# Router scores reduced on GpSimd instead of TensorE, rows of x in another order, and the first graph's loads on two queues

## The diff under test

The scores are summed over the partitions by a `tensor_reduce` of GpSimd into `score_sums`, and the two score matmuls go. `share_out` moves from the first step of run 1 to the third, `choose` from the second to the fifth, and ScalarE waits for the shares before it overwrites their buffer. Partition p of a block of x now holds rows 8p to 8p + 7 (four for each half) in one transfer, so that the transposes of adj pick every eighth column. For the first graph, the loads of adj and x are spread over the queues of SyncE, ScalarE and GpSimd in another order, and VectorE prepares steps 0 and 1 ahead of the later half of adj. `take_lo` and `sum_blocks` are the two halves of the former `prepare`.

```diff
     x_rows = x.rearrange("b (c p) (i h) -> b c p i h", p=P, i=2)
-    x_blocks = x.rearrange("b (j c r) (i h) -> b i j r c h", j=QUADS, r=QUADRANT, i=2)
+    x_blocks = x.rearrange("b (p j c) (i h) -> b i j p c h", p=P, j=2, i=2)
     w_blocks = expert_w.rearrange("e (j t p) (i k) -> e i j p t k", j=2, p=P, i=2)
...
         shares = sb("shares", [P, SCORES])
-        scores = sb("scores", [1, SCORES])
+        scores, score_sums = sb("scores", [1, SCORES]), sb("score_sums", [1, SCORES])
         best = sb("best", [1, 8])
...
-        p_first_scores = acc[1][0:1, HC - 1, 0:SCORES]
-        p_scores = acc[0][0:1, HC - 1, 0:SCORES]
         p_gb = acc[0][:, 0, 0:GB]
...
         adj_first_in = [sem(f"adj_first_in{n}") for n in range(C - RAWS)]
+        adj_late_in = [sem(f"adj_late_in{n}") for n in range(C - HC)]
         adj_turned = sem("adj_turned")
...
         def l_landed(b, run):
-            return b * 80 + (64 if run == 0 else 80)
+            return b * 32 + (16 if run == 0 else 32)
...
         def load_x_block(queue, n, b):
-            i, half = n // 2, n % 2
-            for j in range(QUADS):
-                queue.dma_start(L[n][j * QUADRANT:(j + 1) * QUADRANT],
-                                x_blocks[b, i, j][:, half * HC:(half + 1) * HC, :]).then_inc(l_in[n], 16)
+            queue.dma_start(L[n][:], x_blocks[b, n // 2, n % 2]).then_inc(l_in[n], 16)
+
+        def load_first_adj(queue, c, quadrants):
+            tile, landed = (adj_raw[c], adj_in[c]) if c < RAWS else (adj_first[c - RAWS], adj_first_in[c - RAWS])
+            for j in quadrants:
+                queue.dma_start(tile[j * QUADRANT:(j + 1) * QUADRANT], adj_blocks[0, c, j]).then_inc(landed, 16)
...
-                for c in range(RAWS):
-                    load_adj(adj_raw[c], adj_blocks[0, c], adj_in[c])
-                for c in range(RAWS, C):
-                    load_adj(adj_first[c - RAWS], adj_blocks[0, c], adj_first_in[c - RAWS])
+                for c in range(HC):
+                    load_first_adj(sp, c, (0, 1))
+                load_x(0, 0)
+                for c in range(HC, C):
+                    load_first_adj(sp, c, (0, 1))
+                load_x(2, 0)
+                load_x(3, 0)
                 for j in range(QUADS):
...
-                pool.wait_ge(l_in[0], 64)
+                pool.wait_ge(adj_first_in[HC - RAWS - 1], 64)
+                for c in range(HC, C):
+                    for j in (2, 3):
+                        pool.dma_start(adj_first[c - RAWS][j * QUADRANT:(j + 1) * QUADRANT],
+                                       adj_blocks[0, c, j]).then_inc(adj_late_in[c - HC], 16)
+                pool.wait_ge(l_in[2], 16)
                 for c in range(C):
                     sum_rows(0, c, xs[:, 2 * (c % 2):2 * (c % 2) + 2, :], c // 2 * 32 if c > 1 else None)
+                def score(b):
+                    pool.wait_ge(shares_ready, b + 1)
+                    pool.sem_inc(carried, 1)
+                    pool.tensor_reduce(score_sums[:], shares[:], mybir.AxisListType.C, ALU.add).then_inc(scored, 1)
+
+                score(0)
                 with pool.Fori(0, B - 1) as b:
-                    pool.wait_ge(shares_ready, b + 1)
                     pool.wait_ge(out_stored[1], b * 16 + 16)
...
                         sum_rows(b + 1, c, xs[:, 0:2, :], b * 128 + (128 + 16 * c) if c else None)
+                    score(b + 1)
...
-                def no_more(s, u):
-                    pass
-
-                def run_of(b, run, before_pair):
+                def run_of(b, run, before_pair=None):
                     for s in range(STEPS):
...
                         for u in range(2):
-                            before_pair(s, u)
+                            if before_pair is not None:
+                                before_pair(s, u)
                             pe.wait_ge(lo_ready, splits_after(b, run * STEPS + s, u))
                             pair(bank_set, run * STEPS + s, u)
-
-                def score(b, run, of, place):
-
-                    def between(s, u):
-                        if (s, u) == (2, 1):
-                            pe.wait_ge(shares_ready, of + 1)
-                            pe.wait_ge(dve_evac, dve_evac_after(b, run, 1))
-                            pe.matmul(place, ones[:, 0:1], shares[:], start=True, stop=True).then_inc(scored, 1)
-                        if (s, u) == (3, 0):
-                            pe.wait_ge(scores_read, of + 1)
-                    return between
...
                 pe.wait_ge(const_ready, 3)
-                run_of(0, 0, score(0, 0, 0, p_first_scores))
+                run_of(0, 0)
                 with pe.Fori(0, B - 1) as b:
-                    run_of(b, 1, score(b, 1, b + 1, p_scores))
-                    run_of(b + 1, 0, no_more)
+                    run_of(b, 1)
+                    run_of(b + 1, 0)
                 run_of(B - 1, 1, spread_choice)
...
             def _(act):
-                for n in range(4):
-                    load_x_block(act, n, 0)
+                for c in range(HC):
+                    load_first_adj(act, c, (2, 3))
+                load_x_block(act, 1, 0)
                 act.sem_inc(act_evac, ACT_FIRST)
...
                         act.wait_ge(out_stored[2 * i2 + j2], b * 16 + 16)
+                        if s == 4:
+                            act.wait_ge(shares_ready, min(b + 2, B) if isinstance(b, int) else b + 2)
                     if s == 6:
...
                     dve.transpose(adjT[:, :, c * P:(c + 1) * P].rearrange("p c (i r) -> p c i r", r=QUADRANT),
-                                  raw[:].rearrange("p i (c r) -> p c i r", r=QUADRANT)).then_inc(adj_turned, 1)
+                                  raw[:].rearrange("p i (r c) -> p c i r", r=QUADRANT)).then_inc(adj_turned, 1)
...
-                def prepare(b, j, u):
+                def sum_blocks(b, j, u):
...
                         combine(r12, r22, r12, ALU.subtract)
+
+                def take_lo(b, j, u):
+
+                    b, j = b + j // ALL, j % ALL
+                    run, s = divmod(j, STEPS)
+                    q = (2 * j + u) % 4
+                    r = zT if run else adjT
+                    r11, r12, r21, r22 = (quarter(r, i, jj, u) for i in range(2) for jj in range(2))
+                    l11, l12, l21, l22 = (part(t, u) for t in L)
                     dve.wait_ge(hi_ready, splits_after(b, j, u, True))
...
                     dve.tensor_tensor(t_lo[q][:], source, t_hi[q][:].bitcast(F32), ALU.subtract).then_inc(lo_ready, 1)
+
+                def prepare(b, j, u):
+                    sum_blocks(b, j, u)
+                    take_lo(b, j, u)
...
-                def choose(b, place):
+                def choose(b):
                     dve.wait_ge(scored, b + 1)
-                    dve.scalar_tensor_tensor(out=scores[:], in0=place, scalar=1.0 / N, in1=r_b[:],
+                    dve.scalar_tensor_tensor(out=scores[:], in0=score_sums[:], scalar=1.0 / N, in1=r_b[:],
                                              op0=ALU.mult, op1=ALU.add).then_inc(scores_read, 1)
...
                         turn_next(b, TURNS_BEFORE[j - STEPS - 1] + 1)
-                    if j == STEPS:
+                    if j == STEPS + 2:
                         share_out(b + 1)
-                    if j == STEPS + 1:
-                        choose(b + 1, p_scores)
+                    if j == STEPS + 4:
+                        choose(b + 1)
...
                          (adj_in[c], 64) if c < RAWS else (adj_first_in[c - RAWS], 64))
-                prepare(0, 0, 0)
-                prepare(0, 0, 1)
+                for j in range(2):
+                    for u in range(2):
+                        take_lo(0, j, u)
                 for c in range(HC, C):
-                    turn(c, adj_first[c - RAWS], (adj_first_in[c - RAWS], 64))
-                prepare(0, 1, 0)
-                prepare(0, 1, 1)
+                    dve.wait_ge(adj_late_in[c - HC], 32)
+                    turn(c, adj_first[c - RAWS], (adj_first_in[c - RAWS], 32))
+                sum_blocks(0, 1, 0)
+                sum_blocks(0, 1, 1)
                 prepare(0, 2, 0)
...
                         share_out(0)
-                    if j == 1:
-                        choose(0, p_first_scores)
+                    if j == 2:
+                        choose(0)
```

## What the kernel has to compute

```python
scores = x.mean(axis=1) @ router_w + router_b
top1 = jnp.argmax(scores, axis=-1)
W = expert_w[top1]
support = jnp.einsum('bnh,bhk->bnk', x, W)
out = jnp.einsum('bnm,bmk->bnk', adj, support)
# batch norm per expert over all rows of its graphs, then relu
...
x = _layernorm(x + relu(y), axis=-1)
```

## Where the time went without the edit

| | before |
|---|---|
| median of 3 runs (lowest to highest) | 3087.85 us (3086.89 to 3088.42) |
| profiled execution, time | 3086.24 us |
| profiled execution, span | 3084.6 us |
| TensorE matmul busy | 2660.0 us, 86% of the span |
| VectorE busy | 2408.1 us, 78% |
| ScalarE busy | 1661.2 us, 54% |
| GpSimd busy | 170.0 us, 6% |
| mean DMA rate | 171 GB/s |

### One profiled run, no edit

How to read it: one execution, slowest core, us unless ns; L and a number is a source line. 1 busy time by engine, 2 the same in 40 slices (tenths; PEclk the granted TensorE clock), 3 DMA queues, 4 the chain that set the end, 5 groups by cost and what they waited for, 6 DMA issues and landing times.

```text
span 3084.6 us, 36834 instructions
## 1 busy us (share of the span) xinstructions
PE 2660.0 (86%) x11811; PEld 2214.6 (72%) x11811; DVE 2408.1 (78%) x2741; ACT 1661.2 (54%) x1809; POOL 170.0 (6%) x170
## 2 busy tenths in 40 slices
PE   4899999999999999999999999999999996443332
PEld 3778787878787878787878787878787885343332
DVE  5787878787878787888788888888787874886665
ACT  2445454546454545454645464645454554776665
POOL 1101010000000000000000000000101000000000
PEclk9999999999999999999999999999999998776666
DMA  8454646464555455555555555545454525799998
GB/s 178 110 143 124 143 130 142 122 138 128 127 147 114 148 115 153 108 152 112 156 105 159 103 153 110 159 103 156 108 156 109 142 103 218 313 415 413 412 413 321
DMA packets 277980, 528.97 MB, mean 171 GB/s; under 512 B 22018, under 2 KB 87618, under 8 KB 277954
## 3 DMA queue, kind: packets, MB, share of 16 engines
q1 hardware_dynamic: 194434, 327.31, 36.2%
q0 software_dynamic: 32640, 67.12, 12.3%
q10 hardware_dynamic: 50880, 134.22, 11.7%
HBM read 398.56 MB, written 130.02 MB: 171 GB/s over the span
## 4 chain that ended last, share of the span: by engine, by line
PE 66%; issue 21%; DVE 9%; SPq 1%; POOL 1%; ACT 1%; DVEq 0%; DMA 0%; POOLq 0%; ACTq 0%
PE acc L355 66%; DVE s_lo L648 1%; DVE t_lo L651 1%; DVE zT L620 1%; SPq L213 1%; POOL ln_scale L337 1%; DVE out L657 1%; DVE out L689 1%; DVE quadrant_sums L692 1%; ACT s_hi L455 1%; DVE l L620 0%; DVE out L696 0%; DMA adj_first<-in_adj 0%; DVE t_sum L620 0%; DVE s_sum L620 0%
## 5 line engine op out<-in xcount | busy, mean ns | idle before, releaser
L355 PE MATMUL acc<-t_hi,s_hi 128*128 128x512 f32 x3584 | 1411.5, 394 | 42.4 <-DVE t_lo L651 42.4
L355 PE MATMUL acc<-t_lo,s_hi 128*128 128x512 f32 x3584 | 1406.6, 392 | 0.0
L355 PE MATMUL acc<-t_hi,s_lo 128*128 128x512 f32 x3584 | 1406.6, 392 | 0.0
L648 DVE TENSOR_TENSOR s_lo<-l,s_hi 128x1024 fp32r<-128x1024 f32 x384 | 469.3, 1222 | 450.6 <-ACT s_hi L455 450.6
L355 PEld LDWEIGHTS acc<-t_hi,s_hi 128*128 128x128 f32 x3584 | 681.1, 190 | 187.1 <-issue 43.4
L355 PEld LDWEIGHTS acc<-t_hi,s_lo 128*128 128x128 f32 x3584 | 679.9, 190 | 143.7
L355 PEld LDWEIGHTS acc<-t_lo,s_hi 128*128 128x128 f32 x3584 | 681.3, 190 | 141.7
L455 ACT ACTIVATE s_hi<-l 128x1024 fp32r<-128x1024 f32 x384 | 404.4, 1053 | 347.5 <-PE acc L355 347.5
L415 PE MATMUL acc<-ident,out_u 128*128 128x128 f32 x960 | 170.8, 362 | 264.4 <-ACT out_u L558 264.4
L415 PEld LDWEIGHTS acc<-ident,out_u 128*128 128x128 f32 x960 | 163.9, 196 | 271.3 <-issue 271.3
L474 ACT ACTIVATE t_hi<-zT 128x1024 fp32r<-128x1024 f32 x192 | 201.3, 1048 | 173.9 <-DVE zT L620 173.9
(11 more groups left out here) (86 smaller groups left out, 1649.0 us busy)
## 6 DMA issues: line engine op xcount, KB each, us to landing
out<-in_x POOLq DMA_DIRECT2D x128, 512.0 KB, 5.5
l<-in_L_gnn_expert_w SPq DMA_DIRECT2D x64, 1024.0 KB, 5.3
adj_raw<-in_adj SPq DMA_DIRECT2D x488, 128.0 KB, 5.3
l<-in_x SPq DMA_DIRECT2D x240, 256.0 KB, 4.5
outT_scratch<-out ACTq DMA_DIRECT2D x60, 1024.0 KB, 5.3
out_u<-outT_scratch SPq DMA_DIRECT2D x30, 2048.0 KB, 25.1
x_u<-in_x SPq DMA_DIRECT2D x30, 2048.0 KB, 31.3
out_y<-x_u ACTq DMA_DIRECT2D x30, 2048.0 KB, 14.0
```

What stands on the lines that cost most here:

```text
L355: last = pe.matmul(acc[bank_set][:, i, :], st[q][:, t, rows], mv[q][:, t, :], start=(first and t == 0 and n == 0), stop=(close and t == 1 ...
L648: dve.tensor_tensor(s_lo[q][:], source, s_hi[q][:].bitcast(F32), ALU.subtract).then_inc(lo_ready, 1)
```

## On the chip

New time over old: 0.9659, so faster.

The changed kernel takes 2982.74 us (median of 4 runs, 2978.99 to 2984.54) against 3087.37 us (median of 4): a ratio of 0.9659, 95% interval 0.9642 to 0.9676, or 104.6 us less. Its profiled execution has a span of 2982.2 us (3084.6 before).

The account below looks back on a forecast made before the run. The prediction took TensorE to bound the kernel during the graphs. From 3087.85 us it subtracted 68 us for the graphs and 13 us for the start, giving about 3007 us, range 2984 to 3042.

Parts of the forecast that it names:

- Each graph loses about 6 us, 91 us at most.: TensorE around the score matmul: a period of 157.8 us against 151.7 us of work, at most 91 us to regain.
- TensorE then needs those additions only one pair later, 5.4 us, so that stop should vanish.: TensorE's wait for VectorE's additions into out: without the score matmul they are needed 24 matmuls, 5.4 us, later.
- GpSimd's reduction hides.: GpSimd's sum of the scores: it has nearly two steps of time, which should hide it.
- The strided transposes add 0.76 us each, about 6 us of VectorE a graph.: VectorE's eight transposes of adj per graph, reading with a 32-byte stride: about 0.76 us added to each 1.24.
- I give back 1 to 2 us a graph: about 68 us stay.: VectorE's little reserve before the next graph's third step: 1 to 2 us a graph lost, leaving a 68 us gain.
- The start brings 13 us.: First graph: loading step 0's needs first starts TensorE some 15 us earlier; x sums still end late, so 13 us.

## Afterwards

### Why the time fell further than forecast

The main cause is the score matmul in TensorE's order. It made TensorE wait 3.44 us a graph for VectorE's additions, and most of the matmuls right behind the stop started 0.43 us apart instead of 0.23. TensorE in the kernel before, at one such stop:

```profile
1113.16 0.39 PE L355 MATMUL acc<-t_hi,s_lo 128*128 128x512 f32 x1
1116.99 0.20 PE L385 MATMUL acc<-shares,ones 128*1 128x8 f32 x2 [3.44 <-DVE out L657]
...
1117.83 0.63 PE L355 MATMUL acc<-t_hi,s_lo 128*128 128x512 f32 x1
1118.26 0.63 PE L355 MATMUL acc<-t_hi,s_hi 128*128 128x512 f32 x1
```

The granted clock from 1117.6 to 1120.8 us is 0.50, the lower of its two levels (1.2 and 2.4 GHz), after 1.00 up to the stop. Waiting and slower matmuls together were 5.84 us of a period of 158.16. With GpSimd's sum put into the kernel before and nothing moved, the period fell to 152.32 us, exactly that of the changed kernel, and the time from 3086.7 to 2994.3 us: 92.5 of the 104.6 us. The span of that kernel is 10.5 us longer than the changed kernel's, all of it ahead of ScalarE's first copy of a block of out (143.3 against 132.8 us): the rest of the gain is the start.

- *Each graph loses about 6 us, 91 us at most.* Right: 5.84 us, 87.6 in all, of which all came back. The 91 us are 15 times 6.1, from a period of 157.8 us and 151.7 us of work; measured are 158.16 on average and 152.32.
- *TensorE then needs those additions only one pair later, 5.4 us, so that stop should vanish.* Right, and for this reason alone. The prediction named the move of the router's sums behind the additions beside it; with the sums left in front of them the stop vanished just as well, as the additions came 3.44 us late for the matmul and the step behind it begins 5.4 us later.
- *GpSimd's reduction hides.* Right: 1.9 us, asked for some 20 us later.
- *The strided transposes add 0.76 us each, about 6 us of VectorE a graph.* Slightly small: 0.91 us each, 7.3 us a graph; the estimate compared a strided multiplication with an unstrided reduction. The Trainium skill, in "SBUF — State Buffer", section "Door 1: The DMA port swizzle", says that memory lines are 16 bytes, and that an access which goes on to a new line each time pays for it; the trace agrees, as the same transpose takes 1.24 us with neighbouring elements and 2.15 with 32 bytes between them.
- *I give back 1 to 2 us a graph: about 68 us stay.* This is the step that failed. Nothing was given back: all periods are 152.32 us, with TensorE busy throughout, and with unstrided transposes in the changed kernel the period was the same 152.32 us (and the time 3.9 us longer, through the start). The 23 us deducted here are the miss; without them the forecast would have been 2984 us. That this is so close to 2982.7 is partly luck, as 3.4 us too much for the graphs and 2.7 us too little for the start almost cancel. The prediction saw rightly that VectorE's reserve is small in front of the next graph's third step, but charged for it without having measured it. In the changed kernel the second half of that step has its last operand 1.65 us before TensorE needs it, and the fourth step its addition 1.4 us before; with unstrided transposes the first of these leads is 4.4 us. With two of the transposes done twice, 4.4 us more of VectorE in front of that step, the stops came at once (2.35 us a graph) and the kernel took 3045.2 us. So the strided transposes spent the reserve down to under 2 us, but did not overdraw it.
- *The start brings 13 us.* 15.7 us by ScalarE's first copy of out (148.5 to 132.8 us). That TensorE starts some 15 us earlier (17.7 measured) and still waits for late sums of x (11.8 us) was right. In the changed kernel with the former loads put back the first matmul comes 13.8 us later, but the kernel takes only 6.0 us longer, because GpSimd then begins the sums of x at 9.69 us instead of 30.65 and no one waits for them: the new loads pay for the early matmul with late sums. Putting the former order of x back cost 3.9 us; taking the score matmuls out alone had made that copy 5.2 us earlier.

### What to carry to other kernels

A tiny instruction in the busiest engine's queue costs what it waits for, plus slower matmuls behind the stop (here 5.84 us a graph, 3.44 of them waiting); moving it to an idle engine paid here though it runs there many times longer (0.17 us on TensorE, 1.9 on GpSimd), as the result is asked for only 20 us later. When work is added to an engine beside the bottleneck, neither its mean idle time nor a general caution prices it: measure, in the trace, the lead between its last result and the instruction that needs it, at the place where that lead is shortest, and charge only what exceeds it. An earlier first matmul is worth only what the next stop leaves of it.

### What the runs showed of the hardware

- GpSimd sums 8 values over 128 partitions in 1.9 us (1.1 in the first graph). The Trainium skill, "GPSIMD Engine Reference", section "3.2 Cross-partition — where GPSIMD wins", gives 247,699 ns for 2,048 columns; an estimate from that page, by columns, is 1.0 us for eight, and the trace shows nearly twice that.
- Before the change every third period was 1.0 to 1.1 us longer than the others (158.8 to 158.9 us against 157.7 to 157.9); with the stop gone all are 152.32 us. In the five longer ones 11 or 12 matmuls behind the stop start 0.43 us apart, in the others 5 to 8; why the granted clock came back later there is open.
